# A two-layer interaction network: three PSUM banks for each of layer 2's two streams

### Which function is being tuned?

```python
e = jnp.stack([tbl_0[ids[:, 0]], ..., tbl_31[ids[:, 31]]], axis=1)     # 1024 x 32 x 32
x0 = prev = e
for W in (filter_0, filter_1):                  # 1 x 1024 x 128, 1 x 4096 x 128
    z = jnp.einsum('bhd,bmd->bhmd', x0, prev)
    b, h, m, d = z.shape
    z = z.reshape(b, h * m, d)
    cur = jax.nn.relu(jnp.einsum('bpd,pn->bnd', z, W[0]))
    prev = cur
    outs.append(cur)
z = jnp.sum(jnp.concatenate(outs, axis=1), axis=-1)
h = jnp.concatenate([z, dense_ctx], axis=1)
h = jnp.maximum(h @ W_top1 + b_top1, 0.0)
h = jnp.maximum(h @ W_top2 + b_top2, 0.0)
y = h @ W_top3
```

### What was edited?

The scaled groups go round banks 0, 1 and 7, and the chained groups round banks 2, 3 and 6. As 16 isn't a multiple of 3, the last place repeats the middle bank of the three. `groups_done` gives the number of groups of the stream that must have been read before a place's bank may be written: all up to three groups back in most places, up to two back in places 1 and 15, and up to four back in places 0 and 2. (Before: up to two groups back in the scaled stream, up to four in the chained one.)

```diff
@@ -122,8 +122,9 @@
 
 
         bank = ctx.enter_context(nc.psum_tensor("bank", [P, 8, COLS], F32))
-        U_SCALED, ACC1, BASE = 0, 4, 5
-        U_CHAINED, FEATURES = (2, 3, 6, 7), (5, 7)
+        ACC1, BASE = 4, 5
+        U_SCALED, U_CHAINED = (0, 1, 7) * 5 + (1,), (2, 3, 6) * 5 + (3,)
+        FEATURES = (5, 7)
         TOP = ((0, 1, 4, 5), (2, 3, 6, 7))
 
 
@@ -345,7 +346,7 @@
                 act.wait_ge(u_scaled_made, GROUPS * n + g + 1)
                 for j in range(GROUP):
                     f = GROUP * g + j
-                    mul = act.activation(scaled[:, d, g, N * j:N * j + N], bank[:, U_SCALED + g % 2, N * j:N * j + N],
+                    mul = act.activation(scaled[:, d, g, N * j:N * j + N], bank[:, U_SCALED[q], N * j:N * j + N],
                                          ACT.Copy, scale=x_rows[:, r % 8, f, d:d + 1])
                 mul.then_inc(group_scaled, 1)
 
@@ -479,7 +480,7 @@
                     if g:
                         dve.wait_ge(chained, m + j - 3)
                     before = chain[:, d, j, :] if g else scaled_sum[:, d, N * j:N * j + N]
-                    dve.scalar_tensor_tensor(chain[:, d, j, :], bank[:, U_CHAINED[g], N * j:N * j + N],
+                    dve.scalar_tensor_tensor(chain[:, d, j, :], bank[:, U_CHAINED[GROUPS * d + g], N * j:N * j + N],
                                              x_rows[:, slot % 8, GROUP * (GROUPS + g) + j, d:d + 1], before,
                                              ALU.mult, ALU.add).then_inc(chained, 1)
 
@@ -616,6 +617,10 @@
                 return split_product(acc, cur_h[:, slot, d, :], cur_l[:, slot, d, :],
                                      w2_h[:, fields:fields + GROUP, :], w2_l[:, fields:fields + GROUP, :], True, True)
 
+            def groups_done(n, place):
+
+                return n - (3 if place in (0, 2) else 1 if place in (1, QUARTERS - 1) else 2)
+
             def scaled_group(i, inner, d, g, slot):
 
                 if has(i, inner, 0):
@@ -624,15 +629,15 @@
                         pe.wait_ge(cur_lo_ready, i + 1)
                         if isinstance(i, int) and i == 0:
                             pe.wait_ge(w2_lo, 2)
-                    wait_count(pe, group_scaled, n - 1)
-                    group_products(bank[:, U_SCALED + g % 2, :], GROUP * g, d, slot % 4).then_inc(u_scaled_made, 1)
+                    wait_count(pe, group_scaled, groups_done(n, GROUPS * d + g))
+                    group_products(bank[:, U_SCALED[GROUPS * d + g], :], GROUP * g, d, slot % 4).then_inc(u_scaled_made, 1)
 
             def chained_group(i, inner, d, g, slot):
 
                 if has(i, inner, -1):
                     n = GROUPS * (DQ * (i - 1) + d) + g
-                    wait_count(pe, chained, GROUP * (n - 3))
-                    group_products(bank[:, U_CHAINED[g], :], GROUP * (GROUPS + g), d,
+                    wait_count(pe, chained, GROUP * groups_done(n, GROUPS * d + g))
+                    group_products(bank[:, U_CHAINED[GROUPS * d + g], :], GROUP * (GROUPS + g), d,
                                    (slot - 1) % 4).then_inc(u_chained_made, 1)
 
             def turn_features(half):
```

### What does the profiler show before the change?

One profiled execution on the slowest core, in us unless ns is written; L12 is line 12 of the kernel. 1 busy time (PEld: TensorE's weight loads), 2 busy tenths in 40 slices (PEclk: granted clock), 3 DMA queues, 4 the chain that ended last, 5 costly groups with the idle time before them and its releaser, 6 DMA issues.

```text
span 1751.9 us, 32809 instructions
## 1 busy us (share of the span) xinstructions
PE 1655.1 (94%) x7080; PEld 1317.0 (75%) x7080; DVE 1528.0 (87%) x4742; ACT 1372.7 (78%) x4502; POOL 1332.9 (76%) x1036
## 2 busy tenths in 40 slices
PE   0299999999999999999999999999999999999999
PEld 0268788787887788878877888878888778888873
DVE  1249999999999999999989999999999999899884
ACT  1298888888888888888878888888888888888850
POOL 7678888888888888888878888878887876666530
PEclk9999999999999999999999999999999999999999
DMA  3567666666676677666756766766677666767430
GB/s 105 146 136 162 155 137 156 157 158 132 154 161 153 136 159 162 147 142 159 162 117 158 162 131 157 161 154 137 155 161 161 132 152 153 158 134 158 87 74 0
DMA packets 131702, 248.76 MB, mean 142 GB/s; under 512 B 24130, under 2 KB 53058, under 8 KB 131427
## 3 DMA queue, kind: packets, MB, share of 16 engines
q0 software_dynamic: 45056, 138.44, 43.2%
q1 hardware_dynamic: 86498, 109.02, 19.8%
HBM read 100.57 MB, written 12.59 MB: 65 GB/s over the span
## 4 chain that ended last, share of the span: by engine, by line
PE 85%; DVE 5%; issue 3%; ACT 2%; POOL 2%; DMA 1%; SPq 0%; DVEq 0%; ACTq 0%
PE bank L590 28%; PE bank L592 27%; PE bank L591 27%; DVE chain L482 4%; POOL rows L235 2%; ACT work L348 2%; PE bank L610 1%; PE bank L662 1%; DVE pair_z L432 1%; ACT pair_hi L327 0%; PE bank L654 0%; PE bank L652 0%; PE bank L653 0%; POOL pair_lo L247 0%; DMA base<-turned 0%
## 5 line engine op out<-in xcount | busy, mean ns | idle before, releaser
L348 ACT ACTIVATE work<-bank,x_rows 128x128 f32<-128x128 f32 x4096 | 1159.6, 385 | 245.3 <-PE bank L592 235.2
L482 DVE SCALAR_TENSOR_TENSOR chain<-bank,x_rows,chain 128x128 f32<-128x128 f32 x3072 | 848.3, 340 | 61.2 <-PE bank L592 56.7
L590 PE MATMUL bank<-w_h,cur_h 128*128 128x512 f32 x2048 | 811.9, 396 | 17.5 <-ACT work L348 15.4
L592 PE MATMUL bank<-w_l,cur_h 128*128 128x512 f32 x2048 | 798.0, 390 | 0.0
L591 PE MATMUL bank<-w_h,cur_l 128*128 128x512 f32 x2048 | 798.0, 390 | 0.0
L590 PEld LDWEIGHTS bank<-w_h,cur_h 128*128 128x128 f32 x2048 | 384.3, 188 | 139.0 <-ACT work L348 57.2
L592 PEld LDWEIGHTS bank<-w_l,cur_h 128*128 128x128 f32 x2048 | 384.4, 188 | 81.8
L591 PEld LDWEIGHTS bank<-w_h,cur_l 128*128 128x128 f32 x2048 | 384.7, 188 | 75.3
L261 POOL TENSOR_TENSOR scaled_sum<-work 128x512 f32<-128x512 f32 x256 | 341.8, 1335 | 81.4 <-ACT work L348 70.7
L247 POOL TENSOR_TENSOR pair_lo<-pair_z,pair_hi 128x1024 fp32r<-128x1024 f32 x128 | 330.4, 2582 | 66.5 <-ACT pair_hi L327 39.1
L482 DVE SCALAR_TENSOR_TENSOR chain<-bank,x_rows,scaled_sum 128x128 f32<-128x128 f32 x1024 | 285.4, 339 | 69.7 <-PE bank L592 66.1
(11 more groups left out here) (54 smaller groups left out, 580.7 us busy)
## 6 DMA issues: line engine op xcount, KB each, us to landing
work<-work POOLq DMA_DIRECT2D x256, 512.0 KB, 5.0
rot<-turned SPq DMA_DIRECT2D x256, 256.0 KB
base<-turned SPq DMA_DIRECT2D x64, 256.0 KB, 4.4
turned<-columns SPq DMA_DIRECT2D x256, 32.0 KB
last_hl<-turned SPq DMA_DIRECT2D x128, 64.0 KB, 4.2
rows<-tbl,ids_now POOLq DMA_INDIRECT x256, 4.1
turned<-columns SPq DMA_DIRECT2D x256, 16.0 KB
work<-w SPq DMA_DIRECT2D x1, 2048.0 KB, 10.1
```

The costliest lines, as they stand in the source:

```text
L348: mul = act.activation(scaled[:, d, g, N * j:N * j + N], bank[:, U_SCALED + g % 2, N * j:N * j + N], ACT.Copy, scale=x_rows[:, r % 8, f, d ...
L482: dve.scalar_tensor_tensor(chain[:, d, j, :], bank[:, U_CHAINED[g], N * j:N * j + N], x_rows[:, slot % 8, GROUP * (GROUPS + g) + j, d:d + ...
L590: pe.matmul(acc, wh, hi, start=start, stop=False)
L592: return pe.matmul(acc, wh, lo, start=False, stop=stop)
```

### How long did it take before?

| | |
|---|---|
| median of 3 runs | 1754.38 us (1754.09 to 1754.78) |
| profiled execution | 1753.9 us, span 1751.9 us |
| TensorE matmul busy | 1655.1 us (94%) |
| TensorE weight load busy | 1317.0 us (75%) |
| VectorE busy | 1528.0 us (87%) |
| ScalarE busy | 1372.7 us (78%) |
| GpSimd busy | 1332.9 us (76%) |
| chain that ended last, by engine | TensorE 85%, VectorE 5%, issue 3%, ScalarE 2%, GpSimd 2% |
| granted TensorE clock | 9 or more tenths in all 40 slices |

### What happened to the run time?

Change in run time: -0.42%.

The kernel now takes 1747.03 us (median of 6 runs, 1746.31 to 1749.55) against 1754.58 us before on the same chip: a ratio of 0.9958, interval 0.9947 to 0.9968. It is 7.5 us faster.

What follows compares the result with a forecast made beforehand. TensorE was taken to bound the main loop, waiting about 0.28 us a block for ScalarE's banks. 14.6 us from ordinary blocks less 2.6 for late ones gave 12 us: 1742 us, range 1734 to 1757.

Steps and rivals of the forecast that it cites:

- The gain of an ordinary block: Main loop: the 0.28 us that TensorE waits for ScalarE's banks goes in 52 of 64 blocks, 14.6 us.
- the floor of 109 matmuls: One block's TensorE work: 96 matmuls of layer 2 and 13 of layer 1 at 0.227 us need 24.7 us.
- Place 12: TensorE's chained group there must find VectorE's place 9 done; fits by 0.3 us, less what the weight load comes earlier.
- That TensorE is late anyway where VectorE is late: Tile-fold blocks and loop turns: ScalarE waits for VectorE's products and TensorE for ScalarE anyway; 2 to 3 us taken off.
- The feared way to the slow side: VectorE stops TensorE 0.3 to 0.4 us more per block, a whole group in late ones; about 1762 us; slower: chance 0.17.

### Why was the prediction right in direction and too high in amount?

A block here is 128 rows by 4 coordinates of layer 2. It has 16 places, and in each TensorE makes one group for ScalarE and one for VectorE, each in its own bank.

**The main cause is shown.** The kernel is faster because TensorE no longer waits for ScalarE to empty one of two banks. An ordinary block had two such stops, 0.15 to 0.2 us together; TensorE's waits for ScalarE's banks fell from 72.6 to 11.1 us by their records, while those for VectorE's rose from 5.8 to 48.9 us. Ordinary blocks in the outer quarters of the run went from 24.92 to 24.74 us. When VectorE's fourth bank was taken away alone, with ScalarE's two banks kept, the time was 1753.89 us against 1753.15, and the ordinary blocks did not move; so the gain is the third bank's. The forecast was 12 us with a range that reached 3 us slower than before; measured were 7.5 us. The 12 us were 14.6 from ordinary blocks less 2.6 for the late ones and the turns of the loops; by stretches of the profiled executions the ordinary blocks gave 6.5 us, the late ones and the loop's turn together 1.3, and the two ends took 1.3 away. The direction is earned; the size is partly luck, as the ordinary blocks gave 8 us less than forecast and the late ones with the turn 4 us more.

**The gain of an ordinary block was mis-sized.** It was put at 0.28 us for 52 blocks, 14.6 us. Measured are 0.18 us in 23 outer blocks and 0.10 us in 24 middle ones, 6.5 us. Three things were off. There are 47 such blocks, not 52, which is 1.4 us. The block that was measured (24.99 us) came right after the turn of a loop; the mean was 24.92 us in the outer quarters and 24.97 in the middle, which is 2 us. And the changed kernel does not reach the floor of 109 matmuls, 24.7 us, which the prediction had right: outer blocks stay 0.03 us above 24.71 and middle ones 0.16, 4.6 us in all. That is VectorE: with its halving of its sums moved to a later place, the ordinary blocks up to block 53 take 24.71 us in the mean.

**Place 12 was the right spot, and the margin was judged too wide.** The prediction found that TensorE would need VectorE's place 9 at place 12 with 0.3 us to spare, less what the weight load comes earlier. In the outer blocks it fits. In the middle half, where VectorE runs a loop, it doesn't: TensorE loses 0.1 us there in each block. With the halving (0.68 us, between VectorE's places 8 and 9) moved behind place 12 these blocks took 24.71 us, and with VectorE's loop written out 24.76, against 24.87. The wait that the prediction gave as 1.6 us behind VectorE left out 4.2 us at the weight load.

**That TensorE is late anyway where VectorE is late failed for the turn of the loop.** The prediction took 2 to 3 us off for the blocks in which VectorE is late and for the turns of the loops together. The 13 late blocks lost nothing: they gained 2.7 us (339.0 to 336.3), 1.2 of them already with VectorE's bank taken away alone, which is not explained. The turn of VectorE's loop, however, got 1.4 us longer: VectorE stands for 3.5 us, TensorE with one bank less ahead of it stops in one piece for 3.45 us and then runs at a granted clock of 0.50 (1.2 GHz), which costs 2.2 us more; before, its stops were 1.8 us at most and the clock stayed. The three kernels with three banks for VectorE and its loop all have the half clock in this block, and the three with four banks and the loop do not. With VectorE's loop written out that block takes 24.75 us with the new banks, and the whole step from old to new banks is 12.6 us (1747.57 to 1735.01), not 7.5. That this is near the forecast 12 is luck: ordinary blocks give 8.4 us of it, late ones 4.1, the block of the turn 1.1, and the two ends take 0.9 away.

**The two ends were left out.** In the tail TensorE makes chained groups alone, and it is VectorE that bounds it: 104.5 us became 106.4, and 106.4 was also measured with VectorE's bank alone taken away. The last group now waits for VectorE's place 13 instead of 11, because its bank was last used two places before. At the start the opposite holds: blocks 1 and 2 take 31.2 us instead of 33.6. About 1 us of that is the banks (the second took 21.4 us in the old plan and 20.4 in the new one, both without VectorE's loop); the rest lies in the first of them, which scatters from 10.7 to 11.8 us among the kernels with this layout of memory and isn't explained.

**The feared way to the slow side** (VectorE stops TensorE by 0.3 to 0.4 us more in every block than ScalarE did, 1762 us) didn't come: VectorE's stop is 0.1 us in a middle block and replaces two of ScalarE's, which together took about 0.2.

### What carries over to other kernels?

When buffers are moved from one consumer to another, price the donor in every stretch in which it is the late one, not only in the steady state: the fill, the drain, and each turn of a loop. A buffer more is worth no more than the stops that it removes, and these are read from the starts of the instructions, not from the sum of the waits; here a block's stops gave 0.2 us, and one 3.5 us hiccup of the donor took back the gain of seven blocks. Where the number of buffers doesn't divide the number of places, look at the place that repeats a buffer early, above all when it is the last one. Before the second operand of a VectorE instruction is moved out of PSUM to free a bank, look at what GpSimd does at that time.

### What did the runs show of the hardware?

- **A turn of a long loop can stop an engine by itself.** VectorE stood for 3.52 us in the middle of four like instructions, with no releaser, in the block in which its loop of sixteen steps turns over (3.59 us before the change, 3.65 to 4.39 us in the other four kernels that have this loop). With the loop written out there is no such stop, in either bank plan, and block 34 falls from 30.99 to 24.75 us. What the engine does in this time the traces do not tell.
- **One long stop brought the half clock where four short ones did not.** In the block of the turn one stop of 3.3 us idle (2.8 us in the kernel with VectorE's bank alone taken away) was followed by matmuls 0.43 us apart; before the change four stops of 3.7 us idle in sum, the longest 1.6, were not. The length of a stop doesn't settle it: with the base row in SBUF and the old banks a stop of 1.75 us, after one of 0.83, brought the half clock at 580.74 us, and one of 2.18 us at 954.62 did not.
- **Two SBUF operands on VectorE beside GpSimd:** the same 128x512 product takes 668 to 689 ns with one operand in PSUM, in all 256 cases, and 673 to 3343 ns with both in SBUF; the 62 of 256 that took over 900 ns all overlap a sum or difference of GpSimd's.
